# Folding a layer norm's scale into the weights, and moving operands of a fused graph network between SBUF, PSUM and GpSimd

### What is the reference?

```python
def layernorm(x, gamma, beta):
    return (x - mean(x)) * rsqrt(var(x) + 1e-5) * gamma + beta

# part 1: x is (32, 256, 256); 3 layers, hidden width 1024
mask = adj + eye > 0
for l in range(3):
    si, sj = x @ attn_w[l, :d], x @ attn_w[l, d:]
    scores = si[:, :, None] + sj[:, None, :] + attn_b[l]
    scores = where(scores >= 0, scores, 0.2 * scores)      # leaky relu
    attn = softmax(where(mask, scores, -inf))
    h = layernorm(x + attn @ x, g1[l], beta1[l])
    ff = gelu(h @ W1[l] + b1[l]) @ W2[l] + b2[l]
    x = layernorm(h + ff, g2[l], beta2[l])

# part 2: one graph attention layer that keeps the 16 largest weights of a row
Wh = h @ W
e = leaky_relu(Wh @ a1 [:, None] + Wh @ a2 [None, :])
attention = softmax(where(adj > 0, e, -9e15)); drop what is under the 16th largest
out = elu(attention @ Wh)

# whole: x = x + part1(relu(norm(x)), adj); x = x + part2(relu(norm(x)), adj)
```

### Which lines change?

- gamma1 is multiplied into W1 when W1 is split, and beta1 @ W1 is added to b1 by small matmuls (`bias_terms`, `add_bias_terms`), once a layer. `transpose_h` now takes h before gamma1 and beta1. The residual input h * gamma1 + (beta1 + b2) is made beside it on GpSimd.
- gelu writes its result back into PSUM, where `z_ps` now has four banks; both halves of the split read it there. TensorE waits for the split of block f-4 where it waited for the gelu of block f-2. `t_ps` becomes banks 2 and 3 of `z_ps`, and the transposed probabilities go to `s_ps` in the 48 steps.
- leaky relu is 0.2 s + relu(0.8 s) in place of max(0.2 s, s), with s read from PSUM by VectorE.
- the remainder of x (`x_lo`) is made on GpSimd, right behind `x_hi`, where VectorE made it.
- `transpose_h` stands ahead of `contract(t, 2)` where it stood behind it.

```diff
-        z_ps = ctx.enter_context(nc.psum_tensor("z_ps", [P, 2, TOK], F32))
+        z_ps = ctx.enter_context(nc.psum_tensor("z_ps", [P, RING, TOK], F32))
-        t_ps = ctx.enter_context(nc.psum_tensor("t_ps", [P, 2, TOK], F32))
+        t_ps = z_ps[:, 2:4, :]
+        st_ps = s_ps[:, :, :].rearrange("p (b j) d -> p b (j d)", b=GRAPHS)
...
# GpSimd
                 nc.gpsimd.tensor_copy(x_hi[:, :, :], unit_state(u)).then_inc(x_hi_done, 1)
+                wait_alone(pool, x_hi_done, u + 1)
+                nc.gpsimd.tensor_tensor(x_lo[:, :, :], unit_state(u), x_hi[:, :, :].bitcast(F32),
+                                        ALU.subtract).then_inc(x_split, 1)
...
+            def gather_bias(l, u):
                 wait_alone(pool, norm1_done, u + 1)
-                nc.gpsimd.tensor_tensor(h[:, :, :], h[:, :, :], row(l, "gamma1"), ALU.mult
+                hb = h_bias[:, bass.ds(u % 2, 1), :, :].rearrange("p s c d -> p (s c) d")
+                nc.gpsimd.tensor_tensor(hb, h[:, :, :], row(l, "gamma1"), ALU.mult
                                         ).then_inc(gamma1_done, 1)
                 wait_alone(pool, gamma1_done, u + 1)
-                nc.gpsimd.tensor_tensor(h[:, :, :], h[:, :, :], row(l, "beta1"), ALU.add
-                                        ).then_inc(h_done, 1)
...
-                nc.gpsimd.tensor_tensor(
-                    h_bias[:, bass.ds(u % 2, 1), :, :].rearrange("p s c d -> p (s c) d"),
-                    h[:, :, :], row(l, "b2"), ALU.add).then_inc(h_bias_done, 1)
+                nc.gpsimd.tensor_tensor(hb, hb, row(l, "b2"), ALU.add).then_inc(h_bias_done, 1)
...
# ScalarE
-                    ins = nc.scalar.activation(prob[:, c, :], s_ps[:, c, :], ACT.Identity,
-                                               bias=src_b[:, c:c + 1])
+                    ins = nc.scalar.activation(prob[:, c, :], s_ps[:, c, :], ACT.Relu,
+                                               bias=src_b[:, c:c + 1], scale=1.0 - SLOPE)
...
                 act.wait_ge(z_done, FB * t + f + 1)
-                if f >= 2:
-                    act.wait_ge(g_split, FB * t + f - 1)
-                nc.scalar.activation(g_raw[:, f % 2, :], z_ps[:, f % 2, :], ACT.Gelu,
+                nc.scalar.activation(z_ps[:, f % RING, :], z_ps[:, f % RING, :], ACT.Gelu,
                                      bias=b1_col[:, bass.ds(l * FB + f, 1)]).then_inc(g_done, 1)
...
# TensorE
-                if f >= 2:
-                    pe.wait_ge(g_done, FB * t + f - 1)
+                if f >= RING:
+                    pe.wait_ge(g_split, FB * t + f - RING + 1)
...
+            def bias_terms(l):
+                for i in range(2):
+                    pe.wait_ge(w_loaded[i], DMA * (2 * l + 1))
+                for f in range(FB):
+                    for k in range(KB):
+                        ins = nc.tensor.matmul(z_ps[:, 0, f:f + 1], w_raw[:, k, f * P:(f + 1) * P],
+                                               beta1_col(l, k), start=(k == 0), stop=(k == KB - 1))
+                ins.then_inc(bias_terms_done, 1)
...
                 contract(t, 0)
+                if biases is not None:
+                    bias_terms(biases)
                 contract(t, 1)
                 if attends:
                     pe.wait_ge(res1_done, t + 2)
                     scores(t + 2, layer_0=attend_0)
+                if gathers:
+                    transpose_h((norm1_done, t + 2))
                 contract(t, 2)
-                if gathers:
-                    transpose_h((h_done, t + 2))
                 contract(t, 3)
...
# VectorE
-            def x_low(u):
-                dve.wait_ge(x_hi_done, u + 1)
-                nc.vector.tensor_tensor(x_lo[:, :, :], unit_state(u), x_hi[:, :, :].bitcast(F32),
-                                        ALU.subtract).then_inc(x_split, 1)
...
-                nc.vector.scalar_tensor_tensor(prob[:, :, :], prob[:, :, :], SLOPE, prob[:, :, :],
-                                               ALU.mult, ALU.max).then_inc(leaky_done, 1)
+                nc.vector.scalar_tensor_tensor(prob[:, :, :], s_ps[:, :, :], SLOPE, prob[:, :, :],
+                                               ALU.mult, ALU.add).then_inc(leaky_done, 1)
...
-                nc.vector.tensor_tensor(gt_lo[:, f, :], g_raw[:, f % 2, :],
+                nc.vector.tensor_tensor(gt_lo[:, f, :], z_ps[:, f % RING, :],
                                         gt_hi[:, f, :].bitcast(F32), ALU.subtract
                                         ).then_inc(g_split, 1)
...
+            def add_bias_terms(l):
+                dve.wait_ge(bias_terms_done, l + 1)
+                at = b1_col[:, bass.ds(l * FB, FB)]
+                nc.vector.tensor_tensor(at, z_ps[:, 0, 0:FB], at, ALU.add).then_inc(bias_set, 1)
...
-                if l_after is not None:
-                    x_low(t + 2)
                 norm2_moments(t)
```

More of the change, by code:

```diff
@@ L46, in gnn_adjacency_kernel @@
     TOP = 16
+    RING = 4
     DMA = 16
@@ L89, in gnn_adjacency_kernel @@
         neg_diag = sb("neg_diag", [P, P], BF16)
-        b1_col = sb("b1_col", [P, LAYERS * FB], F32)
+        b1_col = sb("b1_col", [P, LAYERS * (FB + 2 * KB)], F32)
         ab_col = sb("ab_col", [P, LAYERS], F32)
@@ L134, in gnn_adjacency_kernel @@
         elu_pos = vec[:, 2, 0:TILES, :]
-        agg_ps = z_ps[:, :, :].rearrange("p b (c d) -> p (b c) d", d=D)
+        agg_ps = z_ps[:, 0:2, :].rearrange("p b (c d) -> p (b c) d", d=D)
         wo_hi, wo_lo = x_hi[:, 0:KB, :], x_lo[:, 0:KB, :]
@@ L188, in gnn_adjacency_kernel @@
         gamma1_done = sem("gamma1_done")
-        h_done = sem("h_done")
+        row_bias_set = sem("row_bias_set")
+        bias_terms_done = sem("bias_terms_done")
+        bias_set = sem("bias_set")
         h_bias_done = sem("h_bias_done")
@@ L260, in wait_input, with gamma1_col, beta1_col @@
                 wait_alone(eng, x_ready, u - GROUPS + 1)
+        def gamma1_col(l, k):
+            return b1_col[:, bass.ds(LAYERS * FB + l * KB + k, 1)]
+        def beta1_col(l, k):
+            return b1_col[:, bass.ds(LAYERS * (FB + KB) + l * KB + k, 1)]
         def weight_chunk(hi, k):
@@ L315, in load_weights @@
                     wait_alone(sp, w_split, CHUNKS * l + k - 1)
+                if k >= 2:
+                    wait_alone(sp, bias_terms_done, l + 1)
                 sp.dma_start(dst, src).then_inc(w_loaded[k % 2], DMA)
@@ L467, in gather_scale, with fold_row_bias @@
                                         ).then_inc(shift1_done, 1)
+            def gather_bias(l, u):
                 wait_alone(pool, norm1_done, u + 1)
-                nc.gpsimd.tensor_tensor(h[:, :, :], h[:, :, :], row(l, "gamma1"), ALU.mult
+                if not (isinstance(u, int) and u < 2):
+                    wait_alone(pool, res2_done, 2 * (u - 1))
+                hb = h_bias[:, bass.ds(u % 2, 1), :, :].rearrange("p s c d -> p (s c) d")
+                nc.gpsimd.tensor_tensor(hb, h[:, :, :], row(l, "gamma1"), ALU.mult
                                         ).then_inc(gamma1_done, 1)
                 wait_alone(pool, gamma1_done, u + 1)
-                nc.gpsimd.tensor_tensor(h[:, :, :], h[:, :, :], row(l, "beta1"), ALU.add
-                                        ).then_inc(h_done, 1)
-            def gather_bias(l, u):
-                wait_alone(pool, h_done, u + 1)
-                nc.gpsimd.tensor_tensor(
-                    h_bias[:, bass.ds(u % 2, 1), :, :].rearrange("p s c d -> p (s c) d"),
-                    h[:, :, :], row(l, "b2"), ALU.add).then_inc(h_bias_done, 1)
+                nc.gpsimd.tensor_tensor(hb, hb, row(l, "b2"), ALU.add).then_inc(h_bias_done, 1)
+            def fold_row_bias(l0, l1):
+                at = vec[:, l0:l1, VEC.index("b2"), :]
+                nc.gpsimd.tensor_tensor(at, at, vec[:, l0:l1, VEC.index("beta1"), :], ALU.add
+                                        ).then_inc(row_bias_set, 1)
             def feed_scale(l, t):
@@ L507, in _ @@
             pool.wait_ge(vec_loaded, DMA)
+            fold_row_bias(0, 1)
             gather_scale(0, 0)
+            pool.wait_ge(row_bias_set, 1)
             gather_bias(0, 0)
             pool.wait_ge(vec_loaded, 2 * DMA)
+            fold_row_bias(1, LAYERS)
+            pool.wait_ge(row_bias_set, 2)
             with pool.Fori(0, GROUPS - AHEAD) as t:
@@ L599, in exps, with transposed_hi @@
                 ins.then_inc(exp_done, 1)
-            def transposed_hi(u):
+            def transposed_hi(u, of=st_ps):
                 if not (isinstance(u, int) and u == 0):
@@ L606, in transposed_hi @@
                     nc.scalar.activation(pt_hi[:, b, :, :].rearrange("p j i -> p (j i)"),
-                                         t_ps[:, b, :], ACT.Copy).then_inc(pt_hi_done, 1)
+                                         of[:, b, :], ACT.Copy).then_inc(pt_hi_done, 1)
             def h_hi(v, base=0):
@@ L625, in gelu @@
             def gelu(l, t, f):
+                if f == 0:
+                    act.wait_ge(bias_set, l + 1)
```

(85 more changed lines are left out.)

### Where does the old version spend its time?

The page is one execution under the profiler, slowest core; times in us unless marked ns, Lnnn a source line. Parts: engine busy times, 40 slices in busy tenths (PEclk is TensorE's granted clock), DMA queues, the critical chain, the costliest instruction groups (busy, mean ns, idle before and its releaser), DMA issues.

```text
span 1885.7 us, 35511 instructions
## 1 busy us (share of the span) xinstructions
PE 1673.8 (89%) x10944; PEld 1510.3 (80%) x10944; DVE 1598.9 (85%) x3738; ACT 1253.4 (66%) x2457; POOL 1102.0 (58%) x773
## 2 busy tenths in 40 slices
PE   2899999999989999999999899999999987788783
PEld 2788888888878888888888788888888877777672
DVE  6799999999898888888888888888888768899994
ACT  3677777777676766676666676676767545676673
POOL 2467676767565555656565656565565665656642
PEclk9899999999999999999999999999999998988996
DMA  5211110101010000000000100000000022232201
GB/s 184 67 40 49 35 52 31 56 28 39 7 34 6 11 6 11 11 6 11 6 11 28 57 6 11 6 11 6 11 11 0 0 68 79 70 97 67 89 23 34
DMA packets 54503, 64.72 MB, mean 34 GB/s; under 512 B 2624, under 2 KB 47168, under 8 KB 54336
## 3 DMA queue, kind: packets, MB, share of 16 engines
q1 hardware_dynamic: 54464, 64.25, 10.6%
HBM read 51.66 MB, written 12.58 MB: 34 GB/s over the span
## 4 chain that ended last, share of the span: by engine, by line
PE 34%; DVE 32%; issue 13%; ACT 9%; POOL 9%; DVEq 2%; DMA 1%; POOLq 0%; SPq 0%; ACTq 0%
POOL h L469 4%; PE z_ps L769 4%; DVE prob L1301 4%; POOL h L472 4%; PE z_ps L770 4%; PE z_ps L771 4%; DVE gt_lo L1138 4%; DVE stats L977 4%; DVE prob L1052 3%; DVE h L1119 3%; DVE prob L1094 3%; PE y_ps L769 3%; PE t_ps L804 3%; PE s_ps L769 3%; PE y_ps L770 3%
## 5 line engine op out<-in xcount | busy, mean ns | idle before, releaser
L769 PE MATMUL y_ps<-w_hi,gt_hi 128*128 128x256 f32 x1536 | 449.0, 292 | 32.0 <-DVE gt_lo L1138 32.0
L770 PE MATMUL y_ps<-w_lo,gt_hi 128*128 128x256 f32 x1536 | 435.4, 283 | 0.0
L771 PE MATMUL y_ps<-w_hi,gt_lo 128*128 128x256 f32 x1536 | 434.9, 283 | 0.0
L1138 DVE TENSOR_TENSOR gt_lo<-g_raw,gt_hi 128x512 fp32r<-128x512 f32 x384 | 349.1, 912 | 52.1 <-ACT gt_hi L632 52.0
L629 ACT ACTIVATE g_raw<-z_ps,b_col 128x512 f32<-128x512 f32 x384 | 262.8, 684 | 183.7 <-PE z_ps L771 109.4
L769 PEld LDWEIGHTS y_ps<-w_hi,gt_hi 128*128 128x128 f32 x1536 | 294.4, 192 | 50.2 <-DVE gt_lo L1138 43.8
L769 PE MATMUL z_ps<-ht_hi,w_hi 128*128 128x512 f32 x768 | 309.4, 403 | 13.0 <-DVE ht_lo L1132 8.4
L770 PE MATMUL z_ps<-ht_lo,w_hi 128*128 128x512 f32 x768 | 300.8, 392 | 0.0
L771 PE MATMUL z_ps<-ht_hi,w_lo 128*128 128x512 f32 x768 | 300.1, 391 | 0.0
L770 PEld LDWEIGHTS y_ps<-w_lo,gt_hi 128*128 128x128 f32 x1536 | 295.1, 192 | 1.8
L771 PEld LDWEIGHTS y_ps<-w_hi,gt_lo 128*128 128x128 f32 x1536 | 294.8, 192 | 0.0
(11 more groups left out here) (117 smaller groups left out, 4282.5 us busy)
## 6 DMA issues: line engine op xcount, KB each, us to landing
h_bias<-in_adj SPq DMA_DIRECT2D x19, 512.0 KB, 5.0
state<-in_x SPq DMA_DIRECT2D x16, 512.0 KB, 3.7
mask<-mask_store SPq DMA_DIRECT2D x32, 256.0 KB, 2.6
w_raw<-in_x SPq DMA_DIRECT2D x16, 512.0 KB, 4.4
out_x<-state SPq DMA_DIRECT2D x16, 512.0 KB, 3.3
w_raw<-in_adj SPq DMA_DIRECT2D x13, 512.0 KB, 4.5
w_raw<-in_w SPq DMA_DIRECT2D x12, 512.0 KB, 4.0
mask_store<-mask SPq DMA_DIRECT2D x16, 256.0 KB, 4.3
```

Of the source, the lines that this page charges most:

```text
L769: nc.tensor.matmul(out_ap, l_hi, r_hi, start=(first and n == 0), stop=False)
L770: nc.tensor.matmul(out_ap, l_hi, r_lo, start=False, stop=False)
L771: ins = nc.tensor.matmul(out_ap, l_lo, r_hi, start=False, stop=(last and n == len(pairs) - 1))
L1138: nc.vector.tensor_tensor(gt_lo[:, f, :], g_raw[:, f % 2, :], gt_hi[:, f, :].bitcast(F32), ALU.subtract).then_inc(g_split, 1)
```

### What were the times without the change?

| what | value |
|---|---|
| time, median of 3 runs | 1883.96 us (1882.77 to 1885.15) |
| span of the profiled execution | 1885.7 us |
| PE busy | 1673.8 us (89%) |
| PE weight loads busy | 1510.3 us (80%) |
| DVE busy | 1598.9 us (85%) |
| ACT busy | 1253.4 us (66%) |
| POOL busy | 1102.0 us (58%) |
| chain that ended last, by engine | PE 34%, DVE 32%, issue 13%, ACT 9%, POOL 9% |

### Faster or slower?

Change in run time: +12.3%.

| | before | after |
|---|---|---|
| median | 1884.56 us (4 runs, 1882.77 to 1885.6) | 2115.82 us (4 runs, 2114.1 to 2117.74) |
| ratio, with its 95% interval | 1 | 1.1234 (1.1218 to 1.125) |
| PE busy | 1673.8 us (89%) | 1747.2 us (83%) |
| DVE busy | 1598.9 us | 1714.3 us |
| POOL busy | 1102.0 us | 996.5 us |

The change made the kernel 12% slower. VectorE and TensorE are busy for longer although VectorE was given less work and TensorE nearly the same, and GpSimd is busy for less. On VectorE and TensorE instructions became longer, not more.

The account below looks back on a forecast made before the run. TensorE was taken to bound the kernel in the 48 steps. Three quarters of 72 us, 54 us, less about 5 us for bias matmuls and their waits at three layer starts, gave 1835 us, range 1812 to 1862.

Parts of the forecast that it names:

- Both waits go: TensorE's waits in layers 1 and 2, 17.1 us for gelu's remainder and 18.4 us for h over 27 steps, are attacked.
- Gelu's split 0.65 us, leaky relu 1.3 us: On VectorE, gelu's split falls from 2.49 us to 0.65 us each time, leaky relu from 3.01 us to near 1.3.
- VectorE loses 4 to 5 us of work a step: With the shorter split and leaky relu, and freed of x_lo, VectorE has 4 to 5 us less work a step.
- Part 2 hardly moves: Part 2, bound by VectorE's top-16, should hardly change in time.
- x_lo fills the gap: x_lo on GpSimd fills the 2.42 us gap in which VectorE forms source scores; edge scores and exp 1 to 2 us later.
- The strongest way to slower: x_lo on GpSimd blocks source scores for a pass; exp chain sets the step, 1 us more each: 1932 us; slower 0.05.
- 72 us can be won: TensorE's idle time in the 48 steps: 32 steps at 1.3 us plus 15 at 2.0 us, 72 us to win.

### Why was the prediction wrong?

**The main cause.** Folding gamma1 and beta1 took away the wait that kept GpSimd behind the normalisation of h. Before, GpSimd waited 2.42 us for it and then spent its next passes on gamma1 and beta1, so VectorE had formed the target and source scores (the two halves of an attention score, products of x with w_dst and w_src) by the time GpSimd came. After the change GpSimd starts x_hi, x_lo and the two passes of the residual as soon as it has the shift of that normalisation, 7.3 us of three large passes behind a cast, just when VectorE begins the target scores. VectorE's products of two SBUF operands then got through about one for each GpSimd pass (1.06 us on average against 0.42). TensorE waited 256 us in all for the scores' operand where it had waited 16, and its granted clock was 0.91 from 800 to 1600 us. Holding those passes back until the scores were formed, with one wait more and nothing else ("the held kernel" from here on), turned 2115.82 us into 1778.48 us, and the granted clock was 0.99 from 800 to 1400 us. So the place of GpSimd's passes in the step is the cause. The folding, the ring, the PSUM operands and x_lo on GpSimd all stand in the faster, held kernel too.

The Trainium skill states the mechanism: "SBUF — State Buffer", section "Who interferes with whom", says that a VectorE instruction with two SBUF inputs contends with a GpSimd instruction that reads SBUF, that whichever comes first keeps the port pair that the two engines share for its whole length, and that a VectorE cast can take the pair as well, in a two-port mode. Which port an instruction waited for, no trace here shows. The durations agree: 2.62 us for a product of 0.42, ended 0.27 us behind GpSimd's pass, and 2.28 us for a cast of 0.17. The same section says that one SBUF input doesn't contend outside VectorE's two-port modes; the leaky relu with an operand in PSUM took 1.23 us beside a running GpSimd pass, where before, with both operands in SBUF, it took 3.01 us behind one.

**Step by step.**

- *Both waits go:* right. The wait of 17.1 us in 27 steps for gelu's remainder and that of 18.4 us for h are at 0.0 in 22 steps after the change.
- *Gelu's split 0.65 us, leaky relu 1.3 us:* right, 0.69 and 1.22 us.
- *VectorE loses 4 to 5 us of work a step:* right once the collision is gone. Its busy time is 1395.4 us in the held kernel against 1598.9, some 4.2 us for each of 48 steps; as changed, it rose to 1714.3.
- *Part 2 hardly moves:* right. From the last matmuls of the feed-forward products to the end it is 347 us before and 343 after.
- *x_lo fills the gap in which VectorE forms the source scores, so edge scores and exp may come 1 to 2 us later:* this is the step that failed. The collision was seen and mis-sized three ways. It was counted as one pass, but the passes of the residual follow close behind: with x_lo back on VectorE the kernel still took 1927.11 us. It was put on the source scores, where it would only delay edge scores and exp, but it fell on the target scores, which TensorE needs first. And one pass was taken to cost its own length once, when each short instruction behind it met the next pass: three products and the cast took 8.6 us, from 943.77 to 952.38 us, where the same four take 1.3 us in the held kernel. That the source scores would be hit was read from the timing of the step before, and the change moved that timing: before, GpSimd had its shift 1.17 us after VectorE began the target scores, after the change at the same moment (943.43 us). It is so in each of the 16 steps of the two traces between 700 and 1000 us. One step of the kernel before, the first target product and the shift (timeline):

```profile
884.04 0.42 DVE L1052 SCALAR_TENSOR_TENSOR prob<-state,vec 128x256 bf16 x1
...
884.77 0.44 POOL L466 TENSOR_TENSOR shift<-neg_mean,rstd 128x4 f32<-128x4 f32 x1 [0.22 <-POOL neg_mean L462]
```

- *The strongest way to slower, that x_lo blocks the source scores and the exp chain sets the step, at 1 us a step:* the right collision, on the wrong path and at a fifth of its size. What TensorE waited for was the target scores' remainder (`dst_lo`) and not the exp chain, and 231 us over 48 steps are 4.8 us a step over the kernel before. In one step that the trace shows, the part from the start of the second feed-forward product (contract) to the start of the next first one (expand) took 21.81 us, against 13.77 us with the passes held back. Of those 8.0 us, the wait is 5.7 (the first two tiles of the contract and the wait behind them took 11.46 us against 5.75), and slower matmuls are 2.3: scores 2.57 against 1.40 us, the transposes of h 1.55 against 0.79, the last two tiles 6.23 against 5.83. Those stand in the stretches in which the granted clock was 0.50 and 0.92, right after TensorE had stood still for 5.5 us. The prediction had no term for the clock.
- *72 us can be won:* too small, which only the held kernel shows. It won 106 us over the 1884.56 us of the kernel before (103 over the runs timed beside it), about 2.2 us for each of 48 steps. The 72 us were read as TensorE's idle time, and in this profile a matmul's end is modelled and covers part of each gap: a matmul of 0.28 us is followed by the next start after 0.12. Starts show the gap whole. First the kernel before, then the held one (timeline of PE: the first contract, the scores behind it, the next expand):

```profile
880.69 0.28 PE L769 MATMUL y_ps<-w_hi,gt_hi 128*128 128x256 f32 x1
...
887.52 0.39 PE L785 MATMUL s_ps<-mask,neg_diag 128*128 x1
...
896.51 0.40 PE L769 MATMUL z_ps<-ht_hi,w_hi 128*128 128x512 f32 x1
```

```profile
906.67 0.28 PE L796 MATMUL y_ps<-w_hi,gt_hi 128*128 128x256 f32 x1
...
912.42 0.39 PE L812 MATMUL s_ps<-mask,neg_diag 128*128 x1
...
920.44 0.40 PE L796 MATMUL z_ps<-ht_hi,w_hi 128*128 128x512 f32 x1
```

The same matmuls, two tiles of the contract, take 6.83 us before and 5.75 us held; up to the next expand 15.82 and 13.77 us. So this part alone had 2.05 us a step to win where the rows of idle time gave 1.3. The Trainium skill says in "Perfetto Trace Analysis", section "Identifying the Most-Contended Engine", that matmul busy share isn't a good measure of how near TensorE is to its peak; the traces agree: before, PE was busy 380.93 of 400 us, which leaves 5%, and steps became 7% shorter (30.7 to some 28.5 us).

**What stays open.** Why GpSimd's shift came to be ready just when VectorE begins the target scores wasn't followed. Which part of the change brings how much of the 106 us wasn't taken apart. That holding only the target scores free, and not the source scores, would be enough wasn't tried.

### What carries over to other kernels?

A wait that a change removes may be what kept two engines apart: before folding work away, list what the freed engine will start next, and what VectorE is doing with two SBUF operands at that moment. In this kernel VectorE then got one short instruction through per GpSimd pass, or two, whatever its own length, and not a share of the time. Holding the passes back with a semaphore until VectorE read one operand from PSUM took 337 us off. And read what TensorE can win from the starts of equal blocks of matmuls, not from the idle time in the rows.

### What did the runs show that was not expected?

- GpSimd's passes in a row let one VectorE instruction through each in the step shown; with x_lo back on VectorE, two went between a pair of passes. A cast of 128x4 elements waited as long as a product of 128x256 (2.28 and 2.62 us against 0.17 and 0.42).
- The blocking works both ways: beside VectorE's leaky relu with two SBUF operands GpSimd's cast of x took 2.03 us in the kernel before, and 1.04 us in the held kernel. And x_lo moved to GpSimd in the kernel before cost some 18 us, mostly because a GpSimd pass then fell on VectorE's mask of two SBUF operands in layer 0 (1.45 us on average against 0.42).
- A wait of 5.5 us on TensorE was followed by 4.5 us at the lower clock level, and made the matmuls behind it 2.3 us longer in the step shown.
